# Making five of eight pieces of w2's lower halves in the routing turns instead of at the hand-over to the experts

### What is the reference?

```python
h = _layernorm(x) * (1 + ca) + sa
x = x + ga * _L0_attn_ref(h, ...)      # gates g, a; v; causal scan h_t = a_t * h_{t-1} + (1 - a_t) * v_t
h = _layernorm(x) * (1 + cb) + sb
x = x + gb * _L0_ffn_ref(h, ...)
...
probs = softmax(x_flat @ gate_w.T + gate_b)
topk_vals, topk_idx = top_k(probs, 2)
h = relu(einsum('nd,edh->neh', x_flat, w1) + b1)
y = einsum('neh,eho->neo', h, w2) + b2
out_flat = einsum('ne,neo->no', dense_gate, y)
```

### What was edited?

VectorE makes the lower halves of w2 in eight pieces of 512 columns. Pieces 0 to 4 are made in turns 11 to 15, each straight in front of the residual sum of its turn, pieces 5 to 7 where the four pieces were.

```diff
+LOW_IN = (11, 12, 13, 14, 15)
...
+            def w2_low(n):
+
+                piece = slice(n * WP, (n + 1) * WP)
+                dve.wait_ge(w2_hi, n + 1)
+                ins = dve.tensor_tensor(w2lo[:, piece], w2f[:, piece], w2hi[:, piece], ALU.subtract)
+                if n == E * H // WP - 1:
+                    ins.then_inc(w2_split, 1)
+
...
                     along(normalize(g + 3), beside)
+                if g in LOW_IN:
+                    w2_low(LOW_IN.index(g))
                 residual(g)
                 along(stats2(g), beside)
...
             along(range(8), beside)
+            w2_low(LOW_IN.index(NG - 1))
             residual(NG - 1)
...
             x_low(0, 0)
-            w_low(0, w2f, w2hi, w2lo, w2_split)
-            w_low(1, w2f, w2hi, w2lo, w2_split)
+            w2_low(5)
+            w2_low(6)
             x_low(0, 1)
-            w_low(2, w2f, w2hi, w2lo, w2_split)
-            w_low(3, w2f, w2hi, w2lo, w2_split)
+            w2_low(7)
             biases(0, 1)
             split(0, 0)
```

### What does the profiler show before the change?

The page is one execution under the profiler, slowest core; times in us unless marked ns, Lnnn a source line. Parts: engine busy times, 40 slices in busy tenths (PEclk is TensorE's granted clock), DMA queues, the critical chain, the costliest instruction groups (busy, mean ns, idle before and its releaser), DMA issues.

```text
span 525.2 us, 14959 instructions
## 1 busy us (share of the span) xinstructions
PE 423.1 (81%) x4292; PEld 346.0 (66%) x4293; DVE 442.8 (84%) x1275; ACT 300.2 (57%) x757; POOL 218.5 (42%) x325
## 2 busy tenths in 40 slices
PE   2868988868857540599999999999999899999960
PEld 2435555545535540389998888999888888888860
DVE  5989889868749675699999999999999998999960
ACT  1538887857854430267665666656675555555530
POOL 7053232757775567013334433344333333333331
PEclk9968888878876555599999999999999999999985
DMA  8534352533222233313333333333322222222210
GB/s 233 145 116 151 108 172 86 198 118 126 91 93 76 107 128 148 109 52 83 84 84 90 106 85 80 77 72 97 84 76 77 75 72 66 71 72 72 66 39 0
DMA packets 48138, 51.04 MB, mean 97 GB/s; under 512 B 5454, under 2 KB 41759, under 8 KB 48082
## 3 DMA queue, kind: packets, MB, share of 16 engines
q1 hardware_dynamic: 39968, 33.17, 23.1%
q0 software_dynamic: 7040, 16.93, 8.9%
q10 hardware_dynamic: 1074, 0.23, 0.2%
HBM read 27.43 MB, written 24.70 MB: 99 GB/s over the span
## 4 chain that ended last, share of the span: by engine, by line
PE 58%; DVE 12%; issue 11%; POOL 10%; ACT 2%; another core or an unknown queue 2%; DMA 1%; SPq 1%; POOLq 0%; DVEq 0%; ACTq 0%
PE bank L1449 8%; PE bank L1466 7%; PE bank L1465 7%; PE bank L1468 7%; PE bank L1450 7%; PE bank L1451 7%; POOL sorted_rows L562 6%; PE bank L1322 3%; PE bank L1461 3%; PE bank L1435 2%; PE bank L1355 2%; DVE st L845 1%; DMA xs<-in_L_attn_x_dram 1%; PE bank L1336 1%
## 5 line engine op out<-in xcount | busy, mean ns | idle before, releaser
L586 POOL DMA_INDIRECT out_dram<-tg,midx x92 | 105.9, 1151 | 199.0 <-DVE tg L1251 185.0
L748 ACT ACTIVATE xs<-bank,bcols 128x256 f32<-128x256 f32 x368 | 139.4, 493 | 22.3 <-PE bank L1451 22.0
L1466 PE MATMUL bank<-w2hi,w2f 128*128 x736 | 122.9, 220 | 0.0
L1465 PE MATMUL bank<-w2hi,xs 128*128 x736 | 122.7, 220 | 0.0
L1232 DVE TENSOR_TENSOR w2f<-xs 128x1024 f16<-128x1024 f32 x92 | 112.8, 1226 | 3.2
L1468 PE MATMUL bank<-w2lo,xs 128*128 x736 | 101.8, 220 | 0.0
L1449 PE MATMUL bank<-xh,w1hi 128*128 128x256 f16 x368 | 101.5, 276 | 0.3 <-ACT xs L748 0.3
L1450 PE MATMUL bank<-xl,w1hi 128*128 128x256 f16 x368 | 101.5, 276 | 0.0
L1451 PE MATMUL bank<-xh,w1lo 128*128 128x256 f16 x368 | 101.3, 275 | 0.0
L758 ACT ACTIVATE xn<-bank,xs 128x128 f32<-128x128 f32 x92 | 28.7, 363 | 89.4 <-issue 50.9
L562 POOL DMA_INDIRECT sorted_rows<-pay,idx x64 | 65.4, 1021 | 34.1 <-issue 18.4
(11 more groups left out here) (233 smaller groups left out, 714.6 us busy)
## 6 DMA issues: line engine op xcount, KB each, us to landing
xs<-sorted_rows SPq DMA_DIRECT2D x46, 260.0 KB
xs<-sorted_rows SPq DMA_DIRECT2D x47, 128.0 KB, 2.4
sorted_rows<-padt SPq DMA_DIRECT2D x10, 582.0 KB
w2f<-in_L_ffn_w_dram SPq DMA_DIRECT2D x4, 512.0 KB, 3.8
xs<-in_L_ffn_w_dram SPq DMA_DIRECT2D x4, 512.0 KB, 4.0
xs<-in_L_attn_x_dram SPq DMA_DIRECT2D x3, 512.0 KB, 8.6
out_dram<-tg,midx POOLq DMA_INDIRECT x92
sorted_rows<-pay,idx POOLq DMA_INDIRECT x64
```

Of the source, the lines that this page charges most:

```text
L586: pool.indirect_dma_start(out_rows, bass.IndirectOffsetOnAxis(midx[k][:, t:t + 1], 0), yout[k][:, t, :], None, bounds_check=TOK - 1, oob_i ...
L748: ins = act.activation(hf[e][:, cc, :], bank[2 * e + cc // 2][:, (cc % 2) * TW:(cc % 2 + 1) * TW], ACT.Relu, bias=bcols[n % 2][:, e * HC + ...
L1465: pe.matmul(o[t], hh[n % 2][e][:, cc, t * P:(t + 1) * P], whi, start=False, stop=False)
L1466: pe.matmul(o[t], hl[n % 2][e][:, cc, t * P:(t + 1) * P], whi, start=False, stop=False)
```

### How fast was the old version?

| | |
|---|---|
| median of 3 executions | 524.04 us |
| range of the 3 | 519.27 to 524.19 us |
| the profiled execution's own time | 527.01 us |
| its span in the profile | 525.2 us |
| TensorE busy | 423.1 us (81%) |
| VectorE busy | 442.8 us (84%) |
| ScalarE busy | 300.2 us (57%) |
| GpSimd busy | 218.5 us (42%) |
| chain that ended last | PE 58%, DVE 12%, issue 11%, POOL 10% |

### What was predicted before the run?

In the routing turns the chain of waits was taken to run through GpSimd's scatters, not VectorE. Gain 0, cost 0 and 0.2 us on 524.04 us gave 524.2 us, range 519.5 to 527.0.

### What happened to the run time?

Change in run time: +0.48%.

The changed kernel took 524.26 us (median of 29 executions, 520.77 to 527.84 us), the kernel before 522.71 us (29 executions, 518.26 to 524.95 us). The ratio is 1.0048 with a 95% interval of 1.0026 to 1.0070: slower by 2.5 us (0.0048 x 522.71), between 1.4 and 3.7 us. The medians lie only 1.55 us apart; the means of the two sets of 29, 522.05 and 524.56 us, lie 2.5 us apart. Beside the kernel before on one chip a second time, the changed kernel gave 1.0036 [1.0005, 1.0067].

The account below looks back on a forecast made before the run.

Parts of the forecast that it names:

- The term for the added cost: Turns 11 to 15: five added ops of 512 columns, 0.6 to 0.7 us each, counted as 0.2 us in all.
- The hand-over gains nothing: Hand-over to the expert stage: removing about 3 us of VectorE's time only adds idle time before the first tile's cast; gain 0.
- Pieces in VectorE's idle time cost nothing: Turns 13, 14, 15: VectorE idles 1.30, 1.21 and 2.34 us before the residual, so three pieces fit in; cost 0.
- The 1.3 us of turns 11 and 12 vanish: Both residuals move back about 0.65 us each; most vanishes in VectorE's later 5.88 us wait for GpSimd's scales; 0.2 us counted.
- the risk: Late residuals of turns 11 and 12 delay GpSimd's inputs and scatters: 1.3 us, or 3.3 us; slower by over 1%: 0.08.

### Why was the prediction right in its number and wrong in its cost?

**The range and the direction held, by the level.** I forecast no change over 1% and 524.2 us, and the kernel took 524.26 us. But the sum behind it was 0.2 us of added cost on a kernel before of 524.04 us from three executions. With 29 executions the kernel before stands at 522.71 us, and the cost is 2.5 us (interval 1.4 to 3.7). The term for the added cost was set too small, and a level that came from three executions and stood 1.3 us too high made up for it: that 524.2 and 524.26 us agree is luck.

**The hand-over gains nothing: right.** I argued that VectorE's pieces at the hand-over lie hidden in the wait for the first tile. With half of that work gone, VectorE waits 2.57 us for ScalarE before the first split instead of 0.22 us, and the split begins 5.51 us after the start of the first lower half of x instead of 5.66 us. The five subtractions added in turns 11 to 15, with the hand-over left as before, gave 1.0053 [1.0024, 1.0082], the change itself 1.0048 [1.0026, 1.0070].

**Pieces in VectorE's idle time cost nothing: wrong in principle, right in part.** I looked at VectorE alone. In front of the residuals of turns 13, 14 and 15 it had 1.2 to 2.3 us to spare, and the subtractions fitted in. What I left out is GpSimd, which is in use at the same time and carries the chain of waits there. The main cause of the measured outcome is the work put into these turns: the five subtractions added there alone, with the hand-over untouched, cost as much as the whole change, 1.0053. The mechanism in it that the runs show is this: a subtraction reads two operands from SBUF, the on-chip memory, and a scatter or a small operation that GpSimd begins while it runs on VectorE is held back. Each of the five pieces met GpSimd once, in turns 11 to 14 on its unbroken run of scatters and scales: 0.25, 0.46, 0.10 and 0.30 us, 1.1 us together (0.9 us in a second profile). In turn 14 one operation of GpSimd's scale took 0.53 us instead of 0.20, and the stretch around it 13.02 to 13.20 us in four profiles with one subtraction, 12.72 to 12.74 us in five profiles without. That is 0.3 us on the chain for a piece that I had put down as free. In turn 15 the scatter was held too (1.37 us instead of 0.96), but what waited came 2.30 us after the scatter's start as against 2.29 us, so there the count of 0 was right.

The trace of the kernel before already showed this, and I did not look at GpSimd's operations in it. VectorE's product `u<-a,vs`, which has two SBUF operands, and the scatter that begins inside it:

```profile
137.47 0.69 DVE L915 SCALAR_TENSOR_TENSOR u<-a,vs 128x512 f32<-128x512 f32 x1
...
137.58 1.41 POOL L562 DMA_INDIRECT sorted_rows<-pay,idx  x1 [0.30 <-issue]
...
141.82 0.96 POOL L562 DMA_INDIRECT sorted_rows<-pay,idx  x1 [0.30 <-issue]
```

The last of these scatters begins inside the residual sum of turn 13 (141.48 us, 0.69 us long), which takes one operand from PSUM, TensorE's result memory, and one from SBUF, and writes 512 columns to SBUF as the subtraction does. It keeps its 0.96 us. So it is the second SBUF operand, and not the length of the operation or what it writes, that goes with the hold.

**The 1.3 us of turns 11 and 12 vanish: not what decides.** I took VectorE's delay for the risk and let it die out in a wait of 5.88 us for GpSimd. Five operations of the same length in that very wait make the point: as subtractions they gave 1.0081 [1.0047, 1.0114], and one scatter grew from 0.96 to 3.80 us (in its one profile 2.0 us of that came back later in the routing); as reductions with one SBUF operand they gave 1.0022 [0.9992, 1.0053]. With three operations per turn in turns 11 to 15 it was 1.0112 [1.0064, 1.0160] for subtractions and 1.0033 [1.0002, 1.0064] for reductions. VectorE is busy equally long in both. What an idle wait hides is VectorE's own time, not what its operation does to the engine that it waits for.

The Trainium skill states the rule behind it, "SBUF — State Buffer", section "Who interferes with whom": a VectorE instruction with two SBUF inputs contends with a GpSimd instruction that reads SBUF, one with at most one SBUF input (outside certain modes) does not, and `tensor_reduce` never does on this chip. The traces here agree: a scatter that begins inside a row of three took 2.41 us with subtractions and 0.96 us with reductions. The same section tells of a probe in which `tensor_tensor` did not stall DMA, and infers that it leaves free what the making of DMA descriptors needs. The indirect scatters of this kernel are held all the same, to the end of the subtraction. Which part of a scatter waits, the read of its row numbers from SBUF or the making of its descriptors, no trace here shows.

**What stays open.** The collisions in the two profiles of the changed kernel, 1.1 and 0.9 us, are less than half of the 2.5 us, and below its interval's lower end of 1.4 us. At the size of the change, reductions in place of the five subtractions still gave 1.0040 [1.0009, 1.0071]; fifteen gave no more (1.0033). Subtractions in turns 13 to 15 alone gave 0.9997 [0.9972, 1.0022] and in turns 11 and 12 alone 1.0004 [0.9981, 1.0028]. The reductions do not collide, did not cost more when there were three times as many, and still stand 0.3 to 0.4% above the kernel before by the middle of their intervals, and at nearly nothing by their lower ends. A plain delay of VectorE would have grown. Two rivals are left. One is the kernel before itself, whose median moved by 1.8 us between two sets of executions on one chip, 521.72 and 523.55 us; the parts that cost nothing were set against the slower of the two. The other is that any operation added in the turns shifts those behind it, and with them which of the kernel's own two-operand operations meet GpSimd: the scatter of 1.41 us above comes again, at 1.40 to 1.45 us, in six of the ten other profiles and is missing in four, with no plain relation to what was added. Nothing here separates the two. Shown are that work added in the turns is enough for the cost, and that a collision holds GpSimd; its share in the 0.48% is not settled. Nor do single profiles show the whole cost: from the batch of scatters of turn 10 to TensorE's first read of w2's lower halves it is 107.7 us before, 106.6 and 108.0 us with the change, 108.4 us with the five subtractions added and 108.2 us with five reductions.

### What carries over to other kernels?

Before moving a VectorE operation into "idle" time, look at what GpSimd does then: if it scatters or computes on the critical chain, an operation with two SBUF operands holds it up, as the subtractions did here; the reductions with one SBUF operand and the residual with one did not. Work that is hidden where it stands gains nothing by being moved, so its new place can only cost. The trace of before can show it: look for operations of GpSimd that take longer than their like (1.41 us among 0.96 us here) and for what VectorE ran then. Where single executions differ by 6 us and the effect is 2 us, compare stretches between two events in the profiles, and make the suspected cost several times larger before timing it.

### What did the runs show of the hardware that I had not expected?

How exactly a scatter is held: it ended 0.84 us after the single subtraction in which it began (172.56 + 0.68 to 172.71 + 1.37), 0.84 us after a row of three (119.31 + 1.89 to 119.63 + 2.41), and 0.83 us after a row of five (141.23 + 3.09 to 141.35 + 3.80), where it takes 0.96 us by itself. The kernel's own operations with two SBUF operands do the same: in the kernel before a scatter ended 0.83 us after the product `u<-a,vs` (137.47 + 0.69 to 137.58 + 1.41). Back-to-back operations of VectorE can thus shut it out over their seams, but not always: in another place of the kernel with rows of three it took only 1.37 us, though it began 0.15 us into a row of 1.9 us. The small operations of GpSimd went through one by one beside a row of three, at 0.49 to 0.54 us each instead of 0.20 to 0.23.
